# Transposes of the first feed forward's codes: from TensorE and ScalarE to transposing DMAs on SyncE's queue

**Profiler page.** The page is one execution under the profiler, slowest core; times in us unless marked ns, Lnnn a source line. Parts: engine busy times, 40 slices in busy tenths (PEclk is TensorE's granted clock), DMA queues, the critical chain, the costliest instruction groups (busy, mean ns, idle before and its releaser), DMA issues.

```text
span 1791.6 us, 29027 instructions
## 1 busy us (share of the span) xinstructions
PE 1699.0 (95%) x10263; PEld 1196.5 (67%) x10320; DVE 1553.6 (87%) x2947; ACT 1089.8 (61%) x1905; POOL 823.9 (46%) x875
## 2 busy tenths in 40 slices
PE   8697899999997899999999999999999999999999
PEld 5566666666665566666665677777777777764554
DVE  7999989999999899999999877777777778778885
ACT  6799879878998112112111765666666666538877
POOL 3100013131230577666666866666666666744110
PEclk9999999999999999999999999999999999999999
DMA  8655024212333123323334523223232222140001
GB/s 324 250 178 183 25 70 121 71 47 74 116 123 122 59 75 109 86 68 83 79 77 122 150 70 97 71 77 94 67 89 74 76 73 61 35 142 7 24 25 42
DMA packets 81439, 167.24 MB, mean 93 GB/s; under 512 B 9104, under 2 KB 35984, under 8 KB 78096
## 3 DMA queue, kind: packets, MB, share of 16 engines
q1 hardware_dynamic: 78752, 161.39, 30.0%
q10 hardware_dynamic: 2544, 4.00, 0.7%
HBM read 110.83 MB, written 37.75 MB: 83 GB/s over the span
## 4 chain that ended last, share of the span: by engine, by line
PE 56%; DVE 9%; POOL 2%; issue 1%; ACT 1%; DMA 0%; SPq 0%; DVEq 0%; ACTq 0%
PE ps L2343 6%; PE ps L2332 5%; PE ps L1902 4%; PE ps L2401 4%; PE ps L2448 3%; PE ps L2450 3%; PE ps L2449 3%; PE ps L1472 3%; PE ps L2403 3%; PE ps L2402 3%; PE ps L1501 3%; PE ps L1483 3%; PE ps L1857 2%; PE ps L1859 2%; PE ps L1858 2%; PE ps L1880 2%
## 5 line engine op out<-in xcount | busy, mean ns | idle before, releaser
L2371 POOL TENSOR_SCALAR E<-E,ri 128x512 f32<-128x512 f32 x256 | 396.2, 1565 | 182.4 <-DVE ri L2366 182.4
L2141 POOL TENSOR_TENSOR R<-R,R 128x512 f32<-128x512 f32 x128 | 162.2, 1290 | 145.4 <-DVE R L2082 145.4
L2466 ACT ACTIVATE TH<-ps 128x512 fp32r<-128x512 f32 x256 | 140.0, 600 | 142.2 <-PE ps L2343 142.2
L2352 ACT ACTIVATE E<-ps,nm 128x512 f32<-128x512 f32 x256 | 175.0, 690 | 79.8 <-DVE nm L2359 79.8
L2517 DVE TENSOR_TENSOR TL<-ps,TH 128x512 fp32r<-128x512 f32 x256 | 165.3, 685 | 32.3 <-ACT TH L2466 30.9
L1961 ACT ACTIVATE KH<-ps 128x512 fp32r<-128x512 f32 x64 | 38.2, 598 | 243.9 <-PE ps L1882 234.2
L1406 POOL TENSOR_SCALAR sc<-sc,gs 128x1 f32<-128x1 f32 x32 | 14.5, 452 | 346.2 <-DVE sc L1275 346.2
L2359 DVE TENSOR_REDUCE nm<-ps 128x1 f32<-128x512 f32 x256 | 162.4, 678 | 8.0 <-PE ps L2332 8.0
L2343 PE MATMUL ps<-CST,E 128*128 128x128 f32 x1024 | 135.4, 274 | 6.8 <-POOL E L2371 5.2
L2343 PEld LDWEIGHTS ps<-CST,E 128*128 128x128 f32 x1024 | 119.3, 141 | 28.5 <-POOL E L2371 8.4
L1266 DVE SCALAR_TENSOR_TENSOR U<-fTH,sc,ps 128x512 f32<-128x512 f32 x128 | 95.0, 744 | 34.0 <-PE ps L1483 28.8
(11 more groups left out here) (251 smaller groups left out, 4735.1 us busy)
## 6 DMA issues: line engine op xcount, KB each, us to landing
wr<-in_wff SPq DMA_DIRECT2D x24, 1024.0 KB, 5.2
aw<-in_wff SPq DMA_DIRECT2D x48, 512.0 KB, 4.0
scratch<-QS SPq DMA_DIRECT2D x128, 128.0 KB, 2.4
KS<-KP SPq DMA_DIRECT2D x64, 256.0 KB, 3.6
QR<-scratch SPq DMA_DIRECT2D x64, 256.0 KB, 3.7
keys<-KST SPq DMA_DIRECT2D x32, 256.0 KB, 2.2
KR<-keys SPq DMA_DIRECT2D x30, 256.0 KB, 3.8
wscr<-awb SPq DMA_DIRECT2D x24, 256.0 KB, 2.3
```

The costliest lines, as they stand in the source:

```text
L2141: e.tensor_tensor(Q.r1[:, z, c, :], Q.r1[:, z, c, :], ask_r2(Q, n)[:, c, :], ALU.add).then_inc(S_["radd"].sem, 1)
L2352: e.activation(A.e[:, x % EB, :], K.PS[x % 4][:], ACT.Exp, bias=A.nm[:, c], accum_out=A.sm[:, c]).then_inc(S_["exp"].sem, 1)
L2371: e.tensor_scalar(A.e[:, x % EB, :], A.e[:, x % EB, :], A.ri[:, x % 8:x % 8 + 1], None, ALU.mult).then_inc(K.S["pl"].sem, 1)
```

**Timings so far.**

- time, median of 3: 1795.22 us (1793.89 to 1795.52)
- span of the profiled execution: 1791.6 us
- TensorE (PE) busy: 1699.0 us, 95%
- VectorE (DVE) busy: 1553.6 us, 87%
- ScalarE (ACT) busy: 1089.8 us, 61%
- GpSimd (POOL) busy: 823.9 us, 46%
- loads of the second feed forward's weights: 48 of 512 KB, 4.0 us from issue to landing
- stores of its ternary weights: 24 of 256 KB, 2.3 us

**Task.**

```python
def act_quant(x):
    scale = 127.0 / jnp.clip(jnp.max(jnp.abs(x), axis=-1, keepdims=True), EPS)
    q = jnp.clip(jnp.round(x * scale), -128.0, 127.0) / scale
    return x + jax.lax.stop_gradient(q - x)

def h_bitlinear(x, w):
    xq = act_quant(fwht(x))
    wq = weight_quant(w)
    return jnp.einsum('bsh,oh->bso', xq, wq)

gate = h_bitlinear(hidden_states, w_gate)        # 512 -> 2048
up = h_bitlinear(hidden_states, w_up)            # 512 -> 2048
return h_bitlinear(jax.nn.silu(gate) * up, w_down)   # 2048 -> 512

# around it
x = x + jnp.tanh(g_xattn[0]) * _L0_xattn_ref(ctx_512, _layernorm(x, axis=-1), ...)
x = x + jnp.tanh(g_ffn[0]) * _L0_ffn_ref(_layernorm(x, axis=-1), ...)
x = x + jnp.tanh(g_xattn[1]) * _L1_xattn_ref(_layernorm(x, axis=-1), ctx_512, ...)
x = x + jnp.tanh(g_ffn[1]) * _L1_ffn_ref(x, ...)
```

**Patch.** For tiles 3 to 15 the transpose of XB into XQT, and for tiles 0 to 12 the two transposes of UB into UQT, are each one transposing DMA from SBUF to SBUF, issued on SyncE's queue. The transposes on TensorE and the copies on ScalarE for these tiles are gone; the others keep them. SyncE's list, which first had all loads for the mean and then the loads and stores for the ternary weights, is ordered by the steps of the other engines, with the transposes among them. What waited for the transposed or freed buffers waits for the DMAs' semaphores instead.

```diff
--- before.py
+++ after.py
@@ -141,7 +141,7 @@
 
 TAKEN = {name + "1": (name + "0", total) for name, total in {
     "gs": 3, "fg": 16, "fac": 16, "fd": 16, "am": 16, "ams": 16, "th": 64, "g": 64, "up": 64, "u": 64, "um": 32, "uq": 32,
-    "ubt": 32, "uqt": 32, "xqt": 16, "xbt": 16, "xb": 16, "xq": 16, "xn": 16, "x2": 16, "dn": 16}.items()}
+    "ubt": 6, "uqt": 6, "xqt": 3, "xbt": 3, "xb": 16, "xq": 16, "xn": 16, "x2": 16, "dn": 16}.items()}
 TAKEN["nxf2"] = ("nf0", 3)
 TAKEN["nxb"] = ("wtot", 1)
 TAKEN["rms"] = ("nxf", 3)
@@ -153,6 +153,8 @@
 for k in range(3):
     TAKEN[f"d_qf{k}"] = (f"d_st{k}", 128)
 TAKEN["d_wv0"] = ("d_st3", 128)
+TAKEN.update({"d_xt00": ("d_kts1", 16), "d_xt01": ("d_kts2", 16), "d_ut000": ("d_kts3", 16), "d_ut001": ("d_ctx1", 16),
+              "d_ut010": ("d_ctx2", 16), "d_ut011": ("d_ctx3", 16)})
 
 TAKEN.update({"hk": ("qk", 8), "kh": ("qke", 8), "kl": ("sim", 16), "big": ("sime", 16), "rmul": ("md0", BISECT), "rope": ("md1", BISECT),
               "radd": ("ma0", BISECT), "qr": ("ma1", BISECT), "qh": ("total0", BISECT), "ql": ("total1", BISECT)})
@@ -920,11 +922,40 @@
     return 46 + 3 * i // 2
 
 
+X_BY_DMA = 3
+U_BY_DMA = 13
+
+
+def x_turned(t):
+
+    return 16 * ((t - 1) // 2)
+
+
+def u_turned(t):
+
+    return 16 * (t // 2 + 1)
+
+
+def feed0_codes_turn(e, w, K, F, t):
+
+    S_ = K.S
+    w.wait_ge(S_["xb0"], t + 1)
+    w.wait_ge(S_["up0"], 4 * t - 4)
+    e.dma_start(F.xqt[:, t % 2, :].rearrange("p (j n) -> p j n", n=128), F.xb[:, t % 2, :], transpose=True).then_inc(S_[f"d_xt0{t % 2}"].sem, 16)
+
+
+def feed0_hidden_turn(e, w, K, F, t, h):
+
+    S_ = K.S
+    w.wait_ge(S_["uq0"], 2 * t + h + 1)
+    w.wait_ge(S_["dn0"], t - 1)
+    e.dma_start(F.uqt[:, t % 2, 8 * h:8 * h + 8, :], F.ub[:, t % 2, 1024 * h:1024 * h + 1024], transpose=True).then_inc(S_[f"d_ut0{t % 2}{h}"].sem, 16)
+
+
 def feed0_sync(e, w, K, F, Q):
     S_ = K.S
 
-
-    for i in range(24):
+    def first_load(i):
         w.wait_ge(S_["wq"], NW)
         w.wait_ge(S_["total0"], BISECT if i == 1 else 0)
         w.wait_ge(S_["total1"], BISECT if i == 2 else 0)
@@ -932,14 +963,43 @@
         w.wait_ge(S_["xg"], 16 if i == 3 else 0)
         w.wait_ge(S_["aabs"], i - 3)
         e.dma_start(F.aw[:, slot(i)], piece(K.wff1, i)).then_inc(S_[f"d_aw{i % 4}"].sem, 16)
-    for i in range(24 + 3):
+
+    def load(i):
+        w.wait_ge(S_["aabs"], 24)
+        w.wait_ge(S_["aout"], i - 3)
+        e.dma_start(F.aw[:, slot(i)], piece(K.wff1, i)).then_inc(S_[f"d_aw{i % 4}"].sem, 16)
+
+    def store(i):
+        w.wait_ge(S_["aout"], i + 1)
+        e.dma_start(piece(K.wscr, i), F.awb[:, i % 2]).then_inc(S_[f"d_ws{i % 2}"].sem, 16)
+
+    for i in range(5):
+        first_load(i)
+    made = 0
+    for step in range(14, 73):
+        t = (step - 6) // 4
+        if step % 4 == 2 and X_BY_DMA <= t < NT:
+            feed0_codes_turn(e, w, K, F, t)
+        t = (step - 23) // 4
+        if step % 4 == 3 and 0 <= t < U_BY_DMA:
+            feed0_hidden_turn(e, w, K, F, t, 1)
+        if step >= 14 and step - 9 < 24:
+            first_load(step - 9)
+        while made < 27 and (step > 37 if made < 3 else made_at(made - 2) < step):
+            if made < 24:
+                load(made)
+            if made >= 3:
+                store(made - 3)
+            if made in (19, 20):
+                ask_loads(e, w, K, Q, made - 19)
+            made += 1
+        t = (step - 22) // 4
+        if step % 4 == 2 and 0 <= t < U_BY_DMA:
+            feed0_hidden_turn(e, w, K, F, t, 0)
+    for i in range(made, 27):
         if i < 24:
-            w.wait_ge(S_["aabs"], 24)
-            w.wait_ge(S_["aout"], i - 3)
-            e.dma_start(F.aw[:, slot(i)], piece(K.wff1, i)).then_inc(S_[f"d_aw{i % 4}"].sem, 16)
-        if i >= 3:
-            w.wait_ge(S_["aout"], i - 2)
-            e.dma_start(piece(K.wscr, i - 3), F.awb[:, (i - 3) % 2]).then_inc(S_[f"d_ws{(i - 3) % 2}"].sem, 16)
+            load(i)
+        store(i - 3)
         if i in (19, 20):
             ask_loads(e, w, K, Q, i - 19)
 
@@ -976,17 +1036,21 @@
 
     S_, o = K.S, K.PS[0][:].bitcast(BF16)
     w.wait_ge(S_["uq0"], 2 * t + h + 1)
-    w.wait_ge(*F.held[0])
+    if F.held[0]:
+        w.wait_ge(*F.held[0])
     for j in range(8):
         m = e.transpose(o[:, 128 * j:128 * j + 128], F.ub[:, t % 2, 1024 * h + 128 * j:1024 * h + 128 * j + 128], K.identb[:])
     m.then_inc(S_["ubt0"].sem, 1)
-    F.held[0] = S_["uqt0"], 2 * t + h + 1
+    F.held[0] = S_["uqt0"], 2 * (t - U_BY_DMA) + h + 1
 
 
 def feed0_down(e, w, K, F, t):
 
     S_ = K.S
-    w.wait_ge(S_["uqt0"], 2 * t + 2)
+    if t < U_BY_DMA:
+        for h in range(2):
+            w.wait_ge(S_[f"d_ut0{t % 2}{h}"], u_turned(t))
+    w.wait_ge(S_["uqt0"], 2 * (t - U_BY_DMA) + 2)
     w.wait_ge(*F.held[1])
     for c in range(16):
         m = e.matmul(K.PS[1][:], F.uqt[:, t % 2, c, :], K.WD[:, c, :], start=c == 0, stop=c == 15)
@@ -1030,13 +1094,21 @@
     F.held[0] = (S_["xqt0"], t + 1)
 
 
+def feed0_codes_ready(w, K, t):
+
+    if t < X_BY_DMA:
+        w.wait_ge(K.S["xqt0"], t + 1)
+    else:
+        w.wait_ge(K.S[f"d_xt0{t % 2}"], x_turned(t))
+
+
 def feed0_gate(e, w, K, F, x):
     S_, PS = K.S, K.PS
     t, n, k2 = x // 4, x % 4, x % 2
 
     w.wait_ge(S_["x1"], 8 if x < 2 else 0)
     w.wait_ge(S_["wq"], NW if x < 2 else 0)
-    w.wait_ge(S_["xqt0"], t + 1)
+    feed0_codes_ready(w, K, t)
     w.wait_ge(S_["th0"], x - 1)
     for k in range(4):
         m = e.matmul(PS[2 + 2 * k2][:], F.xqt[:, t % 2, 128 * k:128 * k + 128], K.WG[:, k, F.goff + 512 * n:F.goff + 512 * n + 512], start=k == 0, stop=k == 3)
@@ -1060,9 +1132,6 @@
     held = F.held
 
     for step in steps:
-        t = (step - 24) // 4
-        if step % 4 == 0 and 0 <= t < NT:
-            feed0_back(e, w, K, F, t, 1)
         x = step - 12
         if 0 <= x < 4 * NT:
             feed0_hadamard(e, w, K, F, x)
@@ -1072,9 +1141,6 @@
         x = step - 8
         if 0 <= x < 4 * NT:
             feed0_gate(e, w, K, F, x)
-        t = (step - 6) // 4
-        if step % 4 == 2 and 0 <= t < NT:
-            feed0_numbers(e, w, K, F, t)
         t = (step - 2) // 4
         if step % 4 == 2 and 0 <= t < NT:
             feed0_first(e, w, K, F, t)
@@ -1092,9 +1158,6 @@
             w.wait_ge(*held[1])
             e.matmul(PS[1][:, 0:2], K.onesf[:], F.amsum[:], start=True, stop=True).then_inc(S_["atot"].sem, 1)
             held[1] = (S_["ag"], 2)
-        t = (step - 22) // 4
-        if step % 4 == 2 and 0 <= t < NT:
-            feed0_back(e, w, K, F, t, 0)
 
 
 def feed0_weights(e, w, K, F, i):
@@ -1131,7 +1194,7 @@
 def feed0_columns(e, w, K, F, t, h):
 
     S_ = K.S
-    w.wait_ge(S_["ubt0"], 2 * t + h + 1)
+    w.wait_ge(S_["ubt0"], 2 * (t - U_BY_DMA) + h + 1)
     w.wait_ge(S_["dn0"], t - 1)
     e.activation(F.uqt[:, t % 2, 8 * h:8 * h + 8, :], K.PS[0][:].bitcast(BF16).rearrange("p (j n) -> p j n", n=128), ACT.Copy).then_inc(S_["uqt0"].sem, 1)
 
@@ -1165,7 +1228,10 @@
 
     S_ = K.S
     w.wait_ge(S_["xq0"], t + 1)
-    w.wait_ge(S_["xbt0"], t - 1)
+    if t - 2 < X_BY_DMA:
+        w.wait_ge(S_["xbt0"], t - 1)
+    else:
+        w.wait_ge(S_[f"d_xt0{t % 2}"], x_turned(t - 2))
     e.activation(F.xb[:, t % 2, :], F.xq[:, t % 2, :], ACT.Identity, bias=K.nmagic[:]).then_inc(S_["xb0"].sem, 1)
 
 
@@ -1197,9 +1263,6 @@
         x = step - 10
         if 0 <= x < 4 * NT:
             feed0_turned(e, w, K, F, x)
-        t = (step - 6) // 4
-        if step % 4 == 2 and 0 <= t < NT:
-            feed0_codes(e, w, K, F, t)
         t = (step - 20) // 4
         if step % 4 == 0 and 0 <= t < NT:
             shift(e, w, K, F, t, 0)
@@ -1212,18 +1275,12 @@
         x = step - 8
         if 0 <= x < 4 * NT:
             feed0_silu(e, w, K, F, x)
-        t = (step - 23) // 4
-        if step % 4 == 3 and 0 <= t < NT:
-            feed0_columns(e, w, K, F, t, 1)
         t = (step - 3) // 4
         if step % 4 == 3 and 0 <= t < NT:
             feed0_scaled(e, w, K, F, t)
         t = step // 4
         if step % 4 == 0 and t < NT:
             feed0_high(e, w, K, F, t)
-        t = (step - 22) // 4
-        if step % 4 == 2 and 0 <= t < NT:
-            feed0_columns(e, w, K, F, t, 0)
         t = (step - 20) // 4
         if step % 4 == 0 and 0 <= t < NT:
             shift(e, w, K, F, t, 1)
@@ -1242,7 +1299,10 @@
     S_, o = K.S, F.which
     c = slice(1024 * h, 1024 * h + 1024)
     w.wait_ge(S_[f"um{o}"], 2 * t + h + 1)
-    w.wait_ge(S_[f"ubt{o}"], 2 * (t - 2) + h + 1)
+    if o == 0 and 1 < t < U_BY_DMA + 2:
+        w.wait_ge(S_[f"d_ut0{t % 2}{h}"], u_turned(t - 2))
+    else:
+        w.wait_ge(S_[f"ubt{o}"], 2 * (t - 2 - (0 if o else U_BY_DMA)) + h + 1)
     e.tensor_scalar(F.ub[:, t % 2, c], F.u[:, t % F.ru, c], -MAGIC, None, ALU.add).then_inc(S_[f"uq{o}"].sem, 1)
 
 
@@ -1850,7 +1910,7 @@
     elif n == 1:
         w.wait_ge(S_["uev0"], 64)
     else:
-        w.wait_ge(S_["uqt0"], 2 * NT if n > 2 else 0)
```

(4 more changed lines are left out.)

**Outcome.** The edit hardly moved the run time (-0.2%).

The changed kernel takes 1793.0 us (median of 15 executions, 1789.47 to 1796.33) against 1796.0 us for the kernel before beside it (15 executions, 1793.89 to 1799.66): ratio 0.998, 95% interval 0.9971 to 0.9988, a gain of about 3 us, or 0.2%.

What follows compares the result with a forecast made beforehand. VectorE was taken to set the pace, so only its idle time could be gained: 0.48, 1.34 and 2.16 us, 4.0 us together, nothing added or given back elsewhere, giving 1791 us, range 1782 to 1830.

Steps and rivals of the forecast that it cites:

- VectorE sets the pace and the change takes nothing from it: Where the change acts: VectorE busy 39.52 of 40 us between 340 and 380 us, TensorE 39.74; nothing is removed from VectorE.
- 4.0 us were forecast from three stretches: The end can move only by VectorE's idle time in three stretches: 0.48, 1.34 and 2.16 us, together 4.0 us.
- The first term: VectorE's idle time between 340 and 380 us, 0.48 us, counted as fully regained.
- The other two: VectorE's idle time in the two later stretches, 1.34 and 2.16 us, counted as fully regained.
- The reading that ScalarE holds VectorE back late in the stage: With the second feed forward's weights, ScalarE reaches 38.81 and 38.82 of 40 us while VectorE falls to 38.66 and 37.84.
- the strongest way to slower: One queue's three transposes needing 24 us per tile would replace VectorE as pace, costing 3.9 us in 13 tiles; slower overall 0.30.

**Why the forecast held, and which of its steps missed.**

**The main cause.** Two engines, VectorE and TensorE, were both full through most of this stage, at 39.5 and 39.7 of 40 us between 340 and 380 us. The change relieves only one of them, TensorE, besides ScalarE, which had room there. So most of the relief changes nothing: VectorE still had 39.59 of 40 us to do, and between 300 and 540 us TensorE now waited for VectorE's products for 5.1 us, where the kernel before shows no such wait. The gain is VectorE's idle time between 460 and 540 us, where ScalarE too was full and VectorE waited for its SiLU, for 2.8 us before and not at all after. That idle time fell from 3.50 us to 0.72 us. About 0.8 us of it came back elsewhere; the stage became 2.4 us shorter and the kernel 3 us faster (ratio 0.998, 0.9971 to 0.9988).

**That VectorE sets the pace and the change takes nothing from it** was right for this change, but TensorE stood right beside VectorE. With 1.6 us per tile taken from VectorE (a row's largest product sought in a quarter of the row), the kernel before stayed where it was (ratio 0.9998, 0.9986 to 1.001; stage 367.4 us against 367.1) and the changed kernel went to 0.9909 (0.9892 to 0.9925, four executions; stage 351.1 us). With the transposes put back on TensorE, unread, the lightened changed kernel was at 0.9979 again (stage 363.1 us). So what the change frees on TensorE is worth about 12.5 us (1780.0 us against 1792.5), and it lies idle until VectorE has less to do.

**The size: 4.0 us were forecast from three stretches, about 3 came.** The sum was VectorE's idle time of 0.48, 1.34 and 2.16 us. The first term was mis-sized: the 0.48 us between 340 and 380 us stayed at 0.41, in a stretch where VectorE was already full. The other two, 3.50 us, gave 2.78. Of that about 0.8 us were lost again in the rest of the stage, for which nothing was counted: from the first tile's end to the last one's VectorE's idle time fell by 1.96 us, from 6.09 to 4.13. That the total came so near is in part luck, and by time alone it is not settled: the interval of the ratio is a gain of 2.2 to 5.2 us. The forecast of 1791 us also stood on a median of 1795.2 us from three executions; beside the changed kernel, fifteen gave 1796.0.

**The reading that ScalarE holds VectorE back late in the stage** missed half of the cause. ScalarE at 38.8 of 40 us stood out, but with its copies put back (39.0 and 39.4 of 40 us) VectorE stayed full, idle for 0.75 us, the stage lasted 364.5 us and the kernel stayed at 0.9978. With TensorE's transposes put back instead, VectorE was idle for 1.91 us and the stage lasted 365.4 us, at 0.998 and a somewhat higher clock. Only with both put back did the idle time return, 2.99 us, with a stage of 367.4 us, at 0.9992 (0.9982 to 1.0002). So the work of the two engines together made VectorE late, and freeing either one brings back most of it. Why the SiLU comes in time on a full ScalarE once TensorE is relieved, no run separates; that TensorE then delivers the gate product earlier is a guess.

**That a slow queue of transposes could turn the result** was the strongest way to slower; it did not happen. It was priced at 24 us per tile and 1846 us in all, outside the forecast's own range of 1782 to 1830 us. The transfers landed in 2.4 us (128x512) and 4.7 us (128x1024), 11.8 us for a tile's three even end to end, and the last of them had 9.4 us of room for its 4.7. The Trainium skill (VectorE: DVE Perf Modes, section The three transpose paths) lists 1309 ns for one 128x128 block by DMA; here eight blocks landed in 4.7 us, 0.59 us for each, so that figure is not to be multiplied by the number of blocks, and the measurement decides. The Trainium skill (DMA: Bandwidth & Descriptors, section Rules for kernel authors) advises to issue a DMA early and wait on its semaphore late, so that the fixed cost overlaps; the trace agrees, with TensorE waiting for such a transpose once in the stage, for 1.0 us.

**SyncE's new list** was given no term, rightly as far as this can be measured: alone it gave 0.9991 (0.9982 to 1.0001), with VectorE idle for 3.54 us as before. Its stage, 367.9 us against 367.1, shows no gain; by its time a gain of up to 0.2% stays open.

**Whether the clock took some of the gain back**: the mean granted clock was 0.991 for both kernels, over 27 later executions of the kernel before and 15 of the changed one, so nothing shows that it did. The spans of both fall by about 0.8 us for each 0.001 of clock more, and so one profile against one profile (1793.2 us at 0.989, 1791.6 us at 0.995) points the wrong way.

**What to carry to other kernels.**

Where two engines were both at 99%, relief of one was worth only the idle time of the other; read that idle time, stretch by stretch and to the stage's end, before counting the removed work. An engine that looks full beside an idle one is a suspect, not yet the cause: put its work back alone, then together with that of the other suspect, and see whether the idle time returns. What was freed here is room for more: 1.6 us per tile less on VectorE gained nothing before the change and 13 us after it.

**What was not expected of the hardware.**

Issuing a transposing DMA held SyncE's queue for about 1.2 us (median 1196 ns for 128x512, 1254 ns for 128x1024, the longest 4.1 us), where a plain load of 512 KB took 0.33 to 0.43 us in the kernel before (medians of its two rounds of loads). SyncE's list had room for it: TensorE waited for a transpose once, for 1.0 us. And with 39 transposes among them the loads and stores came later: the median landing of 512 KB went from 4.0 to 4.8 us and that of the 256 KB stores from 2.3 to 4.8 us, with the mean busy share of the DMA engines between 340 and 380 us up from 0.18 to 0.34. With the new order of SyncE's list and no transposes they stayed at 3.9 and 2.4 us, so it is the transposes that delay them. It cost the engines nothing that the traces show: the one wait for such a store, 1.8 us on VectorE at the stage's end, is the same before and after.
